# Count matrix: the destination one-hots of eight steps made by one comparison, interleaved by step

### What is the reference?

```python
src, dst = edge_index
agg = jax.ops.segment_sum(x[src], dst, num_segments=N)   # N = 6250, x is (6250, 128)
h = (1.0 + eps) * x + agg
h = relu(batchnorm(h @ W1 + b1)); h = relu(batchnorm(h @ W2 + b2))
x = layernorm(x + h + x)
```

### What does the change do?

The window keys are kept in 16 bits, and the destination one-hots of a round are made by one `tensor_tensor` comparison of 3136 columns, with the step as the innermost of the two dimensions. So each step's one-hot, the moving operand of its matmul, lies at every eighth element of its round's tile, 16 bytes apart. The keys are read from the table by the comparison, and the copy of 32 keys to `keyslot` once in a pass is gone. TensorE is told of a round when all of it is made, and no longer after each four steps. The constant row of column numbers is repeated eight times, and ScalarE's zeroing, which reads it with scale 0, reads every eighth element.

```diff
-        win_key, low_key = arena[:, 0:EDGES], arena[:, EDGES:EDGES + EDGES // 2].bitcast(F16)
-        A0 = 2 * EDGES
-        pair_hot = [arena[:, A0 + u * WC // 2:A0 + (u + 1) * WC // 2].bitcast(F16) for u in range(ARING)]
+        win_key, low_key = (arena[:, j * EDGES // 2:(j + 1) * EDGES // 2].bitcast(F16) for j in range(2))
+        A0 = EDGES
+        pair_hot8 = [arena[:, A0 + u * STRIDE * WC // 2:A0 + (u + 1) * STRIDE * WC // 2].bitcast(F16)
+                     .rearrange("p (w t) -> p w t", t=STRIDE) for u in range(ARING // STRIDE)]
...
-                copy(two_banks(j), iota_w.unsqueeze(1).to_broadcast([P, 2, WC]), scale=0.0).then_inc(sem("windows_taken"), 1)
+                copy(two_banks(j), iota_w8[:, :, 0].unsqueeze(1).to_broadcast([P, 2, WC]), scale=0.0).then_inc(sem("windows_taken"), 1)
...
-                        mm(psum[:, bass.ds(regs[j], WC)], low_hot8[u][:, :, j], pair_hot[u * STRIDE + j],
+                        mm(psum[:, bass.ds(regs[j], WC)], low_hot8[u][:, :, j], pair_hot8[u][:, :, j],
...
-            for g in range(3):
-                v.tensor_scalar(iota_w[:, g * P:(g + 1) * P], iota_f, float(g * P), None, ALU.add)
-            v.tensor_scalar(iota_w[:, 3 * P:WC], iota_f[:, 0:WC - 3 * P], float(3 * P), None, ALU.add)
+            for c in range(0, WC, P):
+                n = min(WC - c, P)
+                v.tensor_scalar(iota_w8[:, c:c + n], spread(iota_f[:, 0:n], STRIDE), float(c), None, ALU.add)
...
-                link.enter(i, 1)
-                dve.wait_ge(sem("pairs_hot"), 8 * i + 1)
-                then(v.tensor_copy(keyslot, win_key[:, bass.ds(i * ARING, ARING)]))
                 for u in range(4):
                     k = 4 * i + u
                     dve.wait_ge(sem("pair_summed"), STRIDE * k + STRIDE)
-                    v.tensor_tensor(low_hot8[u], iota_l8, low_key[:, bass.ds(k * STRIDE, STRIDE)].unsqueeze(1)
-                                    .to_broadcast([P, P, STRIDE]), ALU.is_equal)
-                    for j in range(STRIDE):
-                        q = u * STRIDE + j
-                        last = v.tensor_scalar(pair_hot[q], iota_w, keyslot[:, q:q + 1], None, ALU.is_equal)
-                        if j % 4 == 3:
-                            last.then_inc(sem("pairs_hot"), 1)
-            link.leave(AROUNDS // 4)
+                    for hot_, iota_, keys, n in ((low_hot8[u], iota_l8, low_key, P), (pair_hot8[u], iota_w8, win_key, WC)):
+                        last = v.tensor_tensor(hot_, iota_, keys[:, bass.ds(k * STRIDE, STRIDE)].unsqueeze(1)
+                                               .to_broadcast([P, n, STRIDE]), ALU.is_equal)
+                    last.then_inc(sem("pairs_hot"), 2)
```

More of the change, by code:

```diff
@@ L199, in gnn_kernel @@
         virtual = sb("virtual", [P, AG])
-        keyslot = sb("keyslot", [P, ARING])
         ungate = sb("ungate", [P, NB])
@@ L341, in gnn_kernel @@
         A1 = A0 + max(ARING * WC // 2, 10 * 512)
-        iota_w = arena[:, A1:A1 + WC // 2].bitcast(F16)
-        iota_l8 = arena[:, A1 + WC // 2:A1 + WC // 2 + STRIDE * P // 2].bitcast(F16).rearrange("p (l t) -> p l t", t=STRIDE)
-        A2_ = A1 + WC // 2 + STRIDE * P // 2
+        iota_w8, iota_l8 = (arena[:, A1 + a_ * STRIDE // 2:A1 + b_ * STRIDE // 2].bitcast(F16).rearrange("p (w t) -> p w t", t=STRIDE)
+                            for a_, b_ in ((0, WC), (WC, WC + P)))
+        A2_ = max(A1 + (WC + P) * STRIDE // 2, PAIRS * WC // 2)
         region_i = arena[0:1, A2_:A2_ + ASTEPS].bitcast(I32)
@@ L353, in gnn_kernel @@
         left = [arena[:, u * EC * P:(u + 1) * EC * P] for u in range(2)]
-        assert A4_ + 2 * NV <= AR and 2 * EC * P <= 2 * EDGES
+        assert A4_ + 2 * NV <= AR and 2 * EC * P <= EDGES
         assert ARING * P // 2 + STRIDE * WC <= 2 * STEPS * P + STEPS * ROWW and spare + EDGES <= work.shape[1]
```

### What does the profiler show before the change?

The page is one execution under the profiler, slowest core; times in us unless marked ns, Lnnn a source line. Parts: engine busy times, 40 slices in busy tenths (PEclk is TensorE's granted clock), DMA queues, the critical chain, the costliest instruction groups (busy, mean ns, idle before and its releaser), DMA issues.

```text
span 4462.7 us, 85328 instructions
## 1 busy us (share of the span) xinstructions
PE 3667.1 (82%) x21346; PEld 2306.2 (52%) x21347; DVE 3088.8 (69%) x9596; ACT 1203.9 (27%) x1716; POOL 1841.3 (41%) x1814
## 2 busy tenths in 40 slices
PE   2997799999999999999999994586666666599993
PEld 1775455555555555555555553465444444345552
DVE  2365677777777777777777776578999999923334
ACT  0222011111111111111111111124989898800004
POOL 1101577777777777777777755230000000000000
PEclk9998799999999999999999996656999999999996
DMA  4224233333333333333333330000222222354430
GB/s 85 102 90 132 78 108 106 105 108 105 106 106 106 106 106 108 106 106 106 105 107 106 107 96 25 0 0 22 115 108 115 115 113 110 139 221 202 202 152 29
DMA packets 185074, 464.90 MB, mean 104 GB/s; under 512 B 76154, under 2 KB 106018, under 8 KB 182901
## 3 DMA queue, kind: packets, MB, share of 16 engines
q0 software_dynamic: 82336, 223.26, 17.5%
q1 hardware_dynamic: 89741, 236.68, 13.8%
q10 hardware_dynamic: 12924, 4.23, 0.7%
HBM read 336.37 MB, written 130.13 MB: 105 GB/s over the span
## 4 chain that ended last, share of the span: by engine, by line
PE 70%; DVE 19%; issue 5%; DMA 2%; ACT 2%; DVEq 1%; SPq 1%; POOL 0%; POOLq 0%; ACTq 0%
PE psum L1030 15%; PE psum L982 13%; PE psum L1032 13%; PE psum L1171 10%; DVE arena L1820 9%; DVE work L1816 3%; PE psum L971 3%; PE psum L1156 3%; PE psum L918 2%; DVE work L1511 2%; PE psum L1117 1%; DMA arena<-dst_p 1%; PE psum L922 1%; PE psum L928 1%; PE psum L929 1%
## 5 line engine op out<-in xcount | busy, mean ns | idle before, releaser
L608 POOL DMA_INDIRECT arena<-kvtab,work x1664 | 1656.7, 996 | 852.4 <-issue 531.2
L681 ACT ACTIVATE work<-psum 128x784 f16<-128x784 f32 (+4 forms) x923 | 687.5, 745 | 720.9 <-PE psum L971 326.2
L1030 PE MATMUL psum<-work 128*128 128x136 f32 x3360 | 824.3, 328 | 9.5 <-issue 9.3
L1537 DVE TENSOR_TENSOR acc<-psum,acc 128x136 f32 x1680 | 494.7, 294 | 381.1 <-PE psum L1030 370.4
L1156 PE MATMUL psum<-arena,work 128*128 128x392 f16 x2400 | 511.7, 346 | 278.7 <-DVE arena L1820 188.9
L1032 PE MATMUL psum<-work 128*32 128x145 f32 x3360 | 740.3, 303 | 0.0
L1030 PEld LDWEIGHTS psum<-work 128*128 128x128 f32 x3360 | 519.3, 194 | 289.6 <-issue 280.6
L982 PE MATMUL psum<-Qsplit,work 128*128 x5028 | 607.2, 234 | 66.1 <-issue 57.7
L1820 DVE TENSOR_SCALAR arena<-arena,keyslot 128x392 f16<-128x392 f16 x2400 | 581.7, 320 | 0.0
L982 PEld LDWEIGHTS psum<-Qsplit,work 128*128 128x128 bf16 x5028 | 444.1, 99 | 240.1 <-issue 125.8
L1156 PEld LDWEIGHTS psum<-arena,work 128*128 128x128 f16 x2400 | 319.9, 144 | 470.5 <-issue 452.4
(11 more groups left out here) (320 smaller groups left out, 2947.5 us busy)
## 6 DMA issues: line engine op xcount, KB each, us to landing
adj_d<-work SPq DMA_DIRECT2D x112, 784.0 KB, 3.3
work<-adj_d SPq DMA_DIRECT2D x8, 5488.0 KB, 16.2
arena<-adj_d SPq DMA_DIRECT2D x8, 5488.0 KB, 16.0
arena<-kvtab,work POOLq DMA_INDIRECT x1664
kvtab<-work SPq DMA_DIRECT2D x49, 512.0 KB, 2.6
work<-reset_d SPq DMA_DIRECT2D x104, 64.0 KB
work<-rec_d SPq DMA_DIRECT2D x105, 56.0 KB
rec_d<-work SPq DMA_DIRECT2D x13, 448.0 KB, 5.0
```

Source lines behind the costliest of these rows:

```text
L608: return pool.indirect_dma_start(to, None, table, bass.IndirectOffsetOnAxis(ap=idx, axis=0))
L681: return act.activation(to, of, ACT.Copy, **kw)
L1030: mm(bank[5 + t % RING // 2][:, t % 2 * 256:t % 2 * 256 + SUMW], hot_step((u + 1) % 2, t), rows3[:, t, 0:SUMW], start=True, stop=True).the ...
L1537: v.tensor_tensor(a, bank[5 + t % RING // 2][:, t % 2 * 256:t % 2 * 256 + SUMW], a, ALU.add).then_inc(sem("acc_done"), 1)
```

### What were the times without the change?

| what | before |
|---|---|
| time, median of 3 | 4467.36 us |
| time of the profiled execution | 4464.48 us |
| its span | 4462.7 us |
| TensorE busy | 3667.1 us (82%) |
| VectorE busy | 3088.8 us (69%) |
| ScalarE busy | 1203.9 us (27%) |
| one-hots of 392 columns, first to last start | 3094.1 to 3878.4 us |
| granted TensorE clock from 3300 to 3500 us | 0.98 |

### What was expected?

TensorE was to bound the count-matrix stage: 2.83 us of matmuls plus 0.2 us of register loads, 3.03 us a round, 910 us in 300, 121 us more than VectorE's 788.5; forecast 4590 us, range 4490 to 4690.

### Did it help?

| | before | after |
|---|---|---|
| time, median | 4468.06 us (4 runs) | 5357.6 us (4 runs, 5356.47 to 5358.84) |
| span of the profiled execution | 4462.7 us | 5355.0 us |
| TensorE busy | 3667.1 us | 4827.0 us |
| VectorE busy | 3088.8 us | 3052.6 us |
| ScalarE busy | 1203.9 us | 1565.3 us |

What follows compares the result with a forecast made beforehand.

Steps and rivals of the forecast that it cites:

- The direction and its reason: In the count-matrix stage, TensorE's strided matmuls replace VectorE as the limit; slower by over 0.2%, chance 0.80.
- the price of the stride: Each count-matrix matmul streams 392 columns from every eighth 16-bit element: 141 ns more, 354 ns for 213.
- register loads: Between rounds of count-matrix matmuls on TensorE: an estimated 0.2 us a round, on top of 2.83 us.
- VectorE's gain: One 3136-column comparison replaces eight in a count-matrix round: 2.63 us falls to 2.44 or less, 55 us or more back.
- If the stride had cost the moving operand nothing: Count-matrix stage: TensorE keeps 213 ns, ScalarE's 737 us bind, about 4415 us; faster by over 0.2%, chance 0.18.
- Lines of 16 bytes: SBUF reads: a penalty when each access goes to another line; the two weight loads agreed, no moving operand showed it.

### Why was the prediction wrong?

**The cause.** Interleaving the one-hots by step put the moving operand of each matmul on every eighth 16-bit element, so each of its 392 columns lay in a 16-byte piece of its own, and a matmul took 695 ns in place of 213. 300 rounds of eight such matmuls are 1668 us, where the stage had taken 784. With the moving operand and the zeroing row read contiguously, and all else of the change kept (the reads take other elements, so the counts are not the graph's), the kernel took 4425.1 us and not 5357.6; with only the zeroing row contiguous it took 5346.3 us.

**The direction and its reason were right.** The prediction said that the matmuls, which had waited for VectorE, would become the limit because of their strided operand, and forecast 4590 us, in a range of 4490 to 4690. They did become it: TensorE's waits in this stage fell from 278.7 to 7.0 us.

**The step that failed is the price of the stride.** The prediction took it from the weights of the same matmul: 144 ns for 128 strided columns against 98 for 128 contiguous ones, 46 ns more, and in proportion 141 ns more for 392 moving columns, 354 ns a matmul. It measured 695 ns, so the stride added 482 ns, over three times the estimate. A load of weights was no gauge for the moving read: the weight load stayed at 145 ns, 1.13 ns a column, while the moving read took 1.77 ns a column with the same 16 bytes between elements. Why the two differ no run shows. Nor does the price come on top of the 213 ns: a read that touched half as many 16-byte pieces took 352 ns, so the pieces, at 1.75 to 1.83 ns each, are nearly the whole time of the matmul. The number 354 is by chance what a read at every fourth element takes (352 ns). The missing 341 ns of 2400 matmuls are 818 us, and the time came out 768 us over the forecast; the prediction also added 0.2 us a round for register loads, 60 us, which the longer matmuls hid, since TensorE was idle only 7 us.

**The low clock was not the price.** The prediction named no clock. TensorE was granted 1.2 GHz in the whole stage, and it is tempting to read the 695 ns as twice a 350 ns matmul. But a strided matmul set among seven contiguous ones held the engine 0.68 us at the full clock, and a read at every fourth element took 0.35 us at either clock. The strided matmuls set so held it a median 0.676 us at the full clock and 0.696 us at the half; by these 20 ns the low clock is, as an estimate, under 50 of the 890 us lost.

**VectorE's gain held as a bound, but by a mixed measure.** The prediction let VectorE's round of comparisons fall from 2.63 us to 2.44 or less. The 2.63 is a sum of busy times, which counts overlaps twice and leaves out the key copy; the 2.44 goes from start to start. From start to start a round took 2.45 us before (3098.41 to 3100.86 us), and 3.11 us where the key copy lay between (3100.86 to 3103.97 us); after, while the ring still had room, it took 2.31 us, with no copy:

```profile
3097.14 0.69 DVE L1814 TENSOR_TENSOR work<-arena 128x1024 f16<-128x1024 f16 x1 [3.10 <-DVEq L1807]
...
3099.45 0.69 DVE L1814 TENSOR_TENSOR work<-arena 128x1024 f16<-128x1024 f16 x1
...
3101.76 0.69 DVE L1814 TENSOR_TENSOR work<-arena 128x1024 f16<-128x1024 f16 x1
```

If the stride had cost the moving operand nothing, the prediction had the kernel at 4415 us, with ScalarE as the limit; with both reads contiguous it was 4425.1 us, VectorE and ScalarE each busy 95% of a stretch.

**A cost that the prediction did not name.** ScalarE zeroes banks by reading the row of column numbers with scale 0, and that row became strided too: 1576 ns for 829. Behind the slow matmuls it cost some 11 us at most by the medians (5346.3 us without it, intervals overlapping), but with contiguous matmuls it made ScalarE the limit, 1083 us of work, and the kernel took 4732.2 us, 307 us above the 4425.1 us without it.

**Lines of 16 bytes.** In the kernel with a contiguous zeroing row a moving read that touched 392 pieces of 16 bytes took 695 ns, and one that touched 49 took 199 ns. The Trainium skill, page "Advanced Engine Details and Errata", section "SBUF Cachelines", has a penalty when each access goes to another 16-byte line, and these runs agree. It also asks for at least two hits on a line to absorb the latency. For this moving operand two were not enough: with two elements in every line a matmul took 352 ns, or 358 as neighbouring pairs, against 199 contiguous. No run here tries three to seven.

### What carries over to other kernels?

When a layout is changed to make a producer's instruction longer or denser, price it at every reader, the moving operand of a matmul first: here 16-byte pieces cost some 1.8 ns each, so 392 columns on 392 pieces cost 695 ns. Of the layouts tried only the contiguous one came near the 163 ns of 392 columns at 2.4 GHz: 199 ns by busy time, and one every 0.17 us within a burst. Don't infer a moving read from a weight load, and look for readers that ignore the values, such as a copy with scale 0, since they pay for the stride as well. The interleaved layout costs little on the weights, whose strided load (145 ns) fitted behind the moving read even where that was contiguous.

### What was not expected of the hardware?

- TensorE can be busy 100% of a stretch by the profile, 300.00 us of 300, and be granted 1.2 GHz in all of it. The clock was at this level before the stage's first matmul in both kernels, after a wait of over 6 us; in the kernel before it was at the full 2.4 GHz nearly all the time from 3104 to 3870 us (0.98 to 1.00 on average), and in the changed one it never rose. Why is not shown. With contiguous operands it was busy 64% (127.52 of 200 us) and was granted 2.4 GHz. The Trainium skill, page "TensorE: Matmul & The Clock Gate", section "What's actually happening", has the gate follow how busy the engine has recently been; here the profile's busy time is no guide to that, as a matmul held up by its reads counts as busy. Reading at every fourth element, 352 ns a matmul, it was granted the full clock.
- The strided read of ScalarE doubled an instruction of 784 elements, 829 to 1576 ns, though its scale was 0.
- VectorE's 16-bit comparison of 3136 columns, 1785 ns, ran at 1.76 elements a ns, with each run of eight keys read again for every column.
